# One nine-column root on GpSimd, and the routing stages of each sequence moved one step earlier

## What was changed

One power instruction replaces two: its first eight columns are the mean squares of sequence b, its ninth the variance of sequence b-1. Scaling, residual sum and statistics of a sequence move into the step of its mean squares, normalization, logits, routing and placing into one step earlier, and the loop has a step less. VectorE's instructions stand in a new order. ScalarE copies the heads from PSUM in the step of their attention. TensorE's `keep_warm` calls within the tail are gone, the transposes of the normalized rows stand behind the second product of keys and queries, and `attn_values(0)` with its copy moves from behind the tail to its first steps.

```diff
@@ -310,7 +311,7 @@
         b1_ready, affine_ready, memset_done = sem("b1_ready"), sem("affine_ready"), sem("memset_done")
         fin_turned, fin_ready = sem("fin_turned"), sem("fin_ready")
 
-        LAST = NB + 8
+        LAST = NB + 7
@@ -458,34 +459,30 @@
 
             pool.wait_ge(slots_zeroed, 16)
 
-            def head_rms(b):
-
-                pool.wait_ge(ms_ready, b + 1)
-                pool.tensor_tensor(small[:, 4 + b % 2, :], small[:, 2 + b % 2, :], mhalf[:, 0:NH],
-                                   ALU.pow).then_inc(rms_ready, 1)
-
-            def norm2(b):
-                pool.wait_ge(var2_ready, b + 1)
-                pool.tensor_tensor(rstd2[:, b % 2:b % 2 + 1], veps2[:, b % 2:b % 2 + 1], mhalf[:, 0:1],
-                                   ALU.pow).then_inc(rstd2_ready, 1)
-
-            def scatter(b):
+            def roots(b):
+                lo, hi = (0 if b < NB else NH), (NH + 1 if b > 0 else NH)
+                if b < NB:
+                    pool.wait_ge(ms_ready, b + 1)
+                if b > 0:
+                    pool.wait_ge(var2_ready, b)
+                pool.tensor_tensor(roots_of[:, b % 2, lo:hi], under_root[:, b % 2, lo:hi], mhalf[:, lo:hi],
+                                   ALU.pow).then_inc(roots_ready, 1)
+
+            def scatter(b, k):
 
                 pool.wait_ge(dest_ready, b // 2 + 1)
-                for k in range(TOP_K):
-                    pool.indirect_dma_start(
-                        out=slots_dram[:, :],
-                        out_offset=bass.IndirectOffsetOnAxis(ap=dest[:, b, k:k + 1], axis=0),
-                        in_=xn2[:, b % 8, :], in_offset=None,
-                        bounds_check=SLOTS - 1, oob_is_err=False).then_inc(scattered[b % 8], 16)
+                pool.indirect_dma_start(
+                    out=slots_dram[:, :],
+                    out_offset=bass.IndirectOffsetOnAxis(ap=dest[:, b, k:k + 1], axis=0),
+                    in_=xn2[:, b % 8, :], in_offset=None,
+                    bounds_check=SLOTS - 1, oob_is_err=False).then_inc(scattered[b % 8], 16)
 
             for i in range(LAST):
-                if 2 <= i < NB + 2:
-                    head_rms(i - 2)
-                if 3 <= i < NB + 3:
-                    norm2(i - 3)
+                if 2 <= i < NB + 3:
+                    roots(i - 2)
                 if 7 <= i < NB + 7:
-                    scatter(i - 7)
+                    scatter(i - 7, 0)
+                    scatter(i - 7, 1)
 
 
             pool.wait_ge(gath_zeroed, 1)
@@ -675,21 +672,24 @@
                     nc.scalar.copy(w1_hi[:, c, :], w1_raw[:, c, :]).then_inc(w1_hi_ready, 1)
 
             for i in range(LAST):
-                if 2 <= i < NB + 2:
-                    heads_from_psum(i - 2)
                 if i < NB:
                     decays(2 * i)
                 if i + 1 < NB:
                     query_blocks(2 * i + 2)
                 if i < NB:
                     decays(2 * i + 1)
-                if 4 <= i < NB + 4:
-                    copy_xn2T(i - 4)
+                if 1 <= i < NB + 1:
+                    heads_from_psum(i - 1)
+                if 3 <= i < NB + 3:
+                    copy_xn2T(i - 3)
                 if i + 1 < NB:
                     v_with_ones(i + 1)
 
-                if NB + 1 <= i <= NB + 2:
-                    ffn_weight(i - NB - 1)
+                if i == NB + 1:
+                    ffn_weight(0)
+                    copy_vT(0)
+                if i == NB + 2:
+                    ffn_weight(1)
                 if i == NB + 4:
                     ffn_weight(2)
                     w1_first(0)
@@ -698,7 +698,6 @@
             nc.scalar.activation(wtop[:, :, 0], wtop[:, :, 1], ACT.Exp).then_inc(topexp_ready, 1)
             ffn_weight(4)
             ffn_weight(5)
-            copy_vT(0)
 
 
 
@@ -1034,13 +1033,13 @@
 
             def mean_square(b):
                 need("den2", "ss")
-                vec.scalar_tensor_tensor(out=small[:, 2 + b % 2, :], in0=den2, scalar=HEAD_EPS, in1=ss,
+                vec.scalar_tensor_tensor(out=under_root[:, b % 2, 0:NH], in0=den2, scalar=HEAD_EPS, in1=ss,
                                          op0=ALU.mult, op1=ALU.add).then_inc(ms_ready, 1)
 
             def scale_heads(b):
-                dve.wait_ge(rms_ready, b + 1)
+                dve.wait_ge(roots_ready, b + 1)
                 vec.tensor_tensor(yh[:, :, :], heads_out[:, b % 2, :, 0:HD],
-                                  small[:, 4 + b % 2, :].unsqueeze(2).to_broadcast([P, NH, HD]),
+                                  roots_of[:, b % 2, 0:NH].unsqueeze(2).to_broadcast([P, NH, HD]),
                                   ALU.mult).then_inc(yh_ready, 1)
 
             def add_heads(b):
@@ -1058,14 +1057,15 @@
 
             def var2(b):
                 need("bag2")
-                vec.tensor_scalar(veps2[:, b % 2:b % 2 + 1], bag2[:, b % 2, 1:2], LN_EPS, None,
+                vec.tensor_scalar(under_root[:, (b + 1) % 2, NH:NH + 1], bag2[:, b % 2, 1:2], LN_EPS, None,
                                   ALU.add).then_inc(var2_ready, 1)
 
             def norm2(b):
-                dve.wait_ge(rstd2_ready, b + 1)
+                dve.wait_ge(roots_ready, b + 2)
                 if b >= 8:
                     dve.wait_ge(scattered[b % 8], 32 * (b // 8))
-                vec.tensor_scalar(xn2[:, b % 8, :], xres[:, b, :], bag2[:, b % 2, 0:1], rstd2[:, b % 2:b % 2 + 1],
+                vec.tensor_scalar(xn2[:, b % 8, :], xres[:, b, :], bag2[:, b % 2, 0:1],
+                                  roots_of[:, (b + 1) % 2, NH:NH + 1],
                                   ALU.subtract, ALU.mult).then_inc(xn2_ready, 1)
 
 
@@ -1146,65 +1146,63 @@
             dve.wait_ge(router_in, 32)
             for i in range(LAST):
 
-                one = 2 <= i < NB + 2
-                two = 3 <= i < NB + 3
-                route = i % 2 == 0 and 6 <= i < NB + 6
-                place = i % 2 == 1 and 7 <= i < NB + 7
-                jr, jp = (i - 6) // 2, (i - 7) // 2
+                now = 2 <= i < NB + 2
+                route = i % 2 == 1 and 5 <= i < NB + 5
+                place = i % 2 == 0 and 6 <= i < NB + 6
+                jr, jp = (i - 5) // 2, (i - 6) // 2
                 if 0 < 2 * i - 1 < 2 * NB:
                     weigh(2 * i - 1)
-                if 4 <= i < NB + 4:
-                    norm2(i - 4)
-                if route:
-                    add_router_bias(jr)
-                if one:
+                if now:
                     sum_squares(i - 2)
-                if route:
-                    largest(jr)
-                if one:
                     den_1(i - 2)
-                if two:
-                    scale_heads(i - 3)
-                if route:
-                    largest_at(jr)
-                if one:
                     den_2(i - 2)
                 if i + 1 < NB:
                     query_blocks(2 * i + 3, (0, 1))
-                if one:
+                if now:
                     den_3(i - 2)
-                if two:
-                    add_heads(i - 3)
+                if route:
+                    add_router_bias(jr)
+                if now:
+                    mean_square(i - 2)
+                if route:
+                    largest(jr)
+                if place:
+                    rank_1(jp)
+                if i < NB:
+                    weigh(2 * i)
+                if route:
+                    largest_at(jr)
+                if place:
+                    rank_2(jp)
+                if i + 1 < NB:
+                    query_blocks(2 * i + 3, (2,))
                 if route:
                     chosen_no(jr)
-                if i < NB:
-                    weigh(2 * i)
-                if one:
-                    mean_square(i - 2)
+                if place:
+                    slot_1(jp)
+                if i + 1 < NB:
+                    query_blocks(2 * i + 3, (3,))
                 if route:
                     chosen_mask(jr)
-                if two:
-                    stats2(i - 3)
                 if place:
-                    rank_1(jp)
-                if i + 1 < NB:
-                    query_blocks(2 * i + 3, (2, 3))
+                    slot_2(jp)
+                if 3 <= i < NB + 3:
+                    norm2(i - 3)
+                if now:
+                    scale_heads(i - 2)
                 if route:
                     both_masks(jr)
-                if place:
-                    rank_2(jp)
-                if two:
-                    aggr2(i - 3)
+                if now:
+                    add_heads(i - 2)
                 if route:
                     seen_1(jr)
-                if place:
-                    slot_1(jp)
-                if two:
-                    var2(i - 3)
+                if now:
+                    stats2(i - 2)
                 if route:
                     seen_2(jr)
-                if place:
-                    slot_2(jp)
+                if now:
```

(29 more changed lines are left out.)

## The computation

```python
# first layer, attention, per head
C = qk * D
normalizer = jnp.maximum(jnp.abs(C.sum(-1, keepdims=True)), jnp.exp(-max_log_D))
h = C / (normalizer + EPS) @ v
...
h = h * rsqrt(mean(square(h), axis=-1) + 1e-06)      # per head
x = x + h
...
# first layer, mixture of experts, on _layernorm(x)
logits = xf @ gate_w + gate_b
topk_p, topk_i = jax.lax.top_k(jax.nn.softmax(logits, axis=1), TOP_K)
rank = jnp.cumsum(mask.astype(jnp.int32), axis=0)
slot = jnp.where(mask & (rank <= C), rank - 1, C)
...
xin = x_pad[idx]
h = relu(einsum('ecd,edh->ech', xin, w1) + b1)
out = einsum('ech,ehd->ecd', h, w2) + b2
```

## Where the time went without the edit

| what | value |
|---|---|
| median of 3 runs | 461.16 us (460.91 to 463.29) |
| profiled execution: its own time, its span | 461.6 us, 459.2 us |
| busy share: TensorE, VectorE, ScalarE, GpSimd | 91%, 77%, 61%, 40% |
| granted TensorE clock, 80 to 129 us and 129 to 156 us | 0.93 and 0.68 |
| GpSimd root of eight columns (L464) | x16, mean 1.666 us |
| GpSimd root of one column (L469) | 0.54 us, mostly |
| VectorE waiting for L469, 80 to 129 us | 1.9 us in all, 6 times, longest 0.7 us |
| last scatter issued by GpSimd (L476) | starts at 147.50 us |
| load of the first slots issued (L363) | 150.78 us |
| first matmul of the experts (L1743) | 156.28 us |

### One profiled run, no edit

One profiled execution on the slowest core, in us unless ns is written; L12 is line 12 of the kernel. 1 busy time (PEld: TensorE's weight loads), 2 busy tenths in 40 slices (PEclk: granted clock), 3 DMA queues, 4 the chain that ended last, 5 costly groups with the idle time before them and its releaser, 6 DMA issues.

```text
span 459.2 us, 8268 instructions
## 1 busy us (share of the span) xinstructions
PE 417.8 (91%) x2505; PEld 336.6 (73%) x2505; DVE 354.4 (77%) x1168; ACT 278.8 (61%) x687; POOL 182.1 (40%) x189
## 2 busy tenths in 40 slices
PE   5969999999999999999999999888888789899994
PEld 1536667777645699999999998366776678879773
DVE  6764899999867386766757774269998799889885
ACT  1558788888313556756756663336776387778670
POOL 5210336777886000000000000588876367466520
PEclk9988999999856999999999999979999999999999
DMA  8996050111000425546365430221100000000014
GB/s 267 330 355 219 8 183 25 48 47 40 28 31 18 150 93 176 186 136 216 131 198 163 142 102 29 86 78 46 36 16 1 1 1 1 0 0 0 2 44 138
DMA packets 34135, 43.32 MB, mean 94 GB/s; under 512 B 4802, under 2 KB 28990, under 8 KB 34096
## 3 DMA queue, kind: packets, MB, share of 16 engines
q1 hardware_dynamic: 28768, 34.94, 23.8%
q0 software_dynamic: 3728, 7.86, 5.1%
q10 hardware_dynamic: 1600, 0.05, 0.2%
HBM read 34.46 MB, written 11.53 MB: 100 GB/s over the span
## 4 chain that ended last, share of the span: by engine, by line
PE 40%; DVE 17%; POOL 13%; issue 12%; SPq 8%; ACT 7%; DMA 2%; DVEq 0%; POOLq 0%; ACTq 0%
POOL gath L499 6%; PE bank L1515 5%; PE bank L1743 5%; PE bank L1744 4%; PE bank L1745 4%; DVE w_lo L1142 3%; SPq L346 3%; PE bank L1762 2%; PE bank L1763 2%; PE bank L1761 2%; POOL small L464 2%; POOL rstd L516 2%; PE bank L1612 2%; SPq L342 2%; PE bank L1903 2%
## 5 line engine op out<-in xcount | busy, mean ns | idle before, releaser
L499 POOL DMA_INDIRECT gath<-experts_dram,dest x32 | 34.0, 1063 | 149.1 <-DMA experts_dram<-y_sb 141.2
L1612 PEld LDWEIGHTS bank<-v_aug,scratch 128*128 128x128 f32 x256 | 32.8, 191 | 17.1 <-DVE scratch L948 8.9
L464 POOL TENSOR_TENSOR small<-small,mhalf 128x8 f32<-128x8 f32 x16 | 26.7, 1666 | 43.9 <-DVE small L1037 43.8
L1743 PE MATMUL bank<-xT_hi,w_hi 128*128 128x320 f32 x128 | 41.0, 320 | 2.1 <-issue 1.1
L726 ACT ACTIVATE h_ring<-bank,b_cur 128x320 f32<-128x320 f32 x64 | 32.9, 528 | 13.1 <-PE bank L1745 11.8
L510 POOL TENSOR_TENSOR hg_lo<-xnT,hg_hi 128x512 fp32r<-128x512 f32 x24 | 31.1, 1301 | 23.5 <-ACT hg_hi L765 23.5
L1761 PE MATMUL bank<-h_hi,w_hi 128*128 128x320 f32 x128 | 40.3, 315 | 0.0
L1763 PE MATMUL bank<-h_lo,w_hi 128*128 128x320 f32 x128 | 39.5, 309 | 0.0
L1745 PE MATMUL bank<-xT_hi,w_lo 128*128 128x320 f32 x128 | 39.5, 309 | 0.0
L1744 PE MATMUL bank<-xT_lo,w_hi 128*128 128x320 f32 x128 | 39.5, 309 | 0.0
L1762 PE MATMUL bank<-h_hi,w_lo 128*128 128x320 f32 x128 | 39.5, 309 | 0.0
(11 more groups left out here) (215 smaller groups left out, 1272.4 us busy)
## 6 DMA issues: line engine op xcount, KB each, us to landing
w_raw<-in_L_ffn_w SPq DMA_DIRECT2D x16, 1024.0 KB, 5.6
slots_dram<-zero_row POOLq DMA_DIRECT2D x1, 2560.0 KB, 14.6
ctxT<-in_ctx_T SPq DMA_DIRECT2D x4, 512.0 KB, 8.9
ctx_tok<-in_ctx SPq DMA_DIRECT2D x4, 512.0 KB, 10.8
xin<-slots_dram SPq DMA_DIRECT2D x8, 256.0 KB, 5.1
experts_dram<-y_sb SPq DMA_DIRECT2D x8, 256.0 KB, 4.7
xres<-in_x SPq DMA_DIRECT2D x3, 512.0 KB, 6.4
wraw<-in_qweights_T SPq DMA_DIRECT2D x6, 256.0 KB
```

The costliest lines, as they stand in the source:

```text
L464: pool.tensor_tensor(small[:, 4 + b % 2, :], small[:, 2 + b % 2, :], mhalf[:, 0:NH], ALU.pow).then_inc(rms_ready, 1)
L499: pool.indirect_dma_start(out=gath[:, b % 4, k, :], out_offset=None, in_=experts_dram[:, :], in_offset=bass.IndirectOffsetOnAxis(ap=dest[: ...
L1612: ins = mm(bank[4 + b % 2][:, hh * HA:(hh + 1) * HA], cmat[:, u % 2, h, :], v_aug[:, b % 2, hh, :], start=True, stop=True)
L1743: mm(dst, w1_hi[:, c, fs], xT_hi[:, c, :], start=(c == 0), stop=False)
```

## Expected

The prediction took TensorE and VectorE, both full between 80 and 129 us, to bound the loop, and the tail to be a chain. Loop +2, tail -1.6 and clock +1 gave about +1.5 us: 462.6 us, range 456.0 to 467.5 us.

## On the chip

Change in run time: +2.6%.

The changed kernel is slower: 475.19 us (median of 4 runs, 472.50 to 484.77) against 462.23 us before (4 runs, 460.91 to 463.90). The ratio is 1.0259, with a 95% interval of 1.0188 to 1.0330. The run of 484.77 us, at a lower clock, does not enter the ratio. The profiled execution took 474.19 us, with a span of 472.5 us.

A forecast was written before the change was run, and what follows sets the result against it.

The forecast's parts named there:

- What holds the loop: Loop, 80 to 129 us: TensorE (48.56 of 49.00 us busy) and VectorE (45.94) are both full; GpSimd is not.
- The price and the count of dependent pairs: VectorE in the loop: dependent neighbours cost some 0.13 us per pair; eight more pairs in two steps, about 1 us.
- the loop's term: Loop over some ten routing steps: 4 us lost to VectorE's new order, less 1.9 us, so 2 us slower.
- The credit of 1.9 us: Loop: VectorE waits 1.9 us in all for its second root, the most the merged root can give back.
- The router's bias stopping VectorE until the logits are there: Loop: the router's bias, now ahead of the mean square, can stop VectorE until logits arrive; no size of its own.
- The tail: After the loop: last normalization about when it was; without warming matmuls the 9.1 us behind it become 7.5, 1.6 gained.
- TensorE's clock at the experts' start: Just before the experts: TensorE, its attention values done early, may idle; priced as 1 us of lower clock.
- The sum: Whole kernel: +2 us loop, -1.6 us tail, +1 us clock, about +1.5 us, giving 462.6 us.

## Afterwards

### Why the prediction was wrong

The prediction was 462.6 us, with a range of 456.0 to 467.5 us; the change measured 475.19 us against 462.23 us. The main cause is VectorE's new order. The loop over the sequences is held by VectorE, and the change makes more of its instructions start only after the one ahead has ended: in two steps 20 against 8. In every second step the scaling of the heads, the residual sum, the statistics, their aggregate and the variance stand behind one another, each needing the one before it. Moving these five instructions together in every step of the kernel before, with no other edit, gave 20 such places too and made it 470.57 us where that kernel took 464.31 us, and its nine routed steps (steps 7 to 15 of the loop) 54.24 us long, against 47.80 us before the change and 53.83 us after it.

**What holds the loop: right.** The forecast said that VectorE and TensorE are both full between 80 and 129 us. After the change VectorE is still full (45.98 of 49 us), and TensorE is not any more (44.96 us).

**The price and the count of dependent pairs: right; the loop's term: mis-sized, and this is the step that failed.** The forecast priced a pair at 0.13 us, counted eight more pairs in two steps, and put the loop at 4 us lost, less 1.9 us for the second root that VectorE no longer waits for: +2 us. The loop measured +11.2 us. The forecast left out the split copies and the loop's first steps, and took a credit that was not there. Its own sum was low as well: eight pairs at 0.13 us over its ten steps are 5.2 us, not 4 us. In the trace a pair costs 0.11 to 0.12 us, and of the twelve more places without overlap in two steps eight are such pairs. Over the nine routed steps that is an estimate of 4.1 us. The other four are no data dependences and were not priced: two of the copies of query blocks (32 partitions, 128 elements) in each step, which stood in a pair and now stand singly between other instructions, overlap with neither neighbour. At the same price they are some 2.1 us more, an estimate, and both together are close to the 6.0 us measured. The Trainium skill, page "VectorE: DVE Perf Modes", section "Two Vector instructions with no wait between them", says that an instruction whose operands start at another quadrant of 32 partitions than the previous ones starts only when all earlier ones have finished; the trace agrees, a copy at 109.61 us lasting 0.22 us with the next start at 109.84 us.

The credit of 1.9 us was a misreading of a total. Up to 119 us VectorE waited for the second root for 0.6 us only. The loop's last product of scores and decays starts at 118.34 us, so the rest of the 1.9 us belongs to the tail. And the change did not end that wait: in the loop the normalization starts 0.03 us behind the end of the second root before, and 0.04 us behind the end of the merged root after:

```profile
103.26 0.54 POOL L469 TENSOR_TENSOR rstd<-veps,mhalf 128x1 f32<-128x1 f32 x1
...
103.83 0.47 DVE L1068 TENSOR_SCALAR xn<-xres,bag,rstd 128x256 f32<-128x256 f32 x1 [0.15 <-POOL rstd L469]
```

```profile
102.79 1.83 POOL L468 TENSOR_TENSOR roots_of<-under_root,mhalf 128x9 f32<-128x9 f32 x1 [1.54 <-DVE under_root L1036]
...
104.66 0.41 DVE L1067 TENSOR_SCALAR xn<-xres,bag,roots_of 128x256 f32<-128x256 f32 x1
```

So the nine routed steps lost 6.0 us (0.67 us each), with nothing against it.

**The loop's first steps: not priced.** The forecast spoke of "some ten steps of routing" and left out the steps ahead of them. Steps 3 to 6 lost 4.6 us. There the dependent pairs cost as well: moving the five instructions together in the kernel before cost 1.8 us in these steps. And, with no routing work yet to stand in, VectorE waits up to 0.8 us for the root, which the change puts in series within a step: cutting the root to one column gave 1.7 us back here. It left the nine routed steps at 53.64 us, though 1.2 us of slower copies on VectorE hide a part of its gain there. The remaining 1.1 us, by difference, fit the normalization and routing work that the change brings into these steps a step earlier; that was not measured by itself.

**The router's bias stopping VectorE until the logits are there: did not happen in the loop.** From 50 us to the last product of scores and decays, at 130.4 us, no wait of VectorE on TensorE shows. Two waits for logits, 1.8 us in all, stand in the tail, where the kernel before has one of 2.5 us.

**The tail: right in size, its reason not shown.** The forecast had the last normalization at about its old distance and the stretch behind it 1.6 us shorter, at 7.5 us. It came 1.2 us sooner behind the loop's last product of scores and decays (13.86 against 15.03 us), and the stretch from it to the last destination went from 9.05 to 7.57 us. The forecast's reason was that the warming matmuls are gone from between. No run took these out alone, and in two kernels that keep them the stretch was shorter still: 6.08 us with the five VectorE instructions moved together in the kernel before, and 5.44 us with VectorE's whole new order there (and TensorE's transposes moved as in the change). TensorE's granted clock differed: 1.00 in the last (142 to 148 us), 0.50 over the whole stretch in the changed kernel (144 to 152 us). How much each did stays open.

**TensorE's clock at the experts' start: right in kind, too small.** The forecast gave 1 us; from the first expert matmul into the experts' second product the changed kernel took 9.8 us, 2.4 us more than before. With the first attention values put back behind the tail, TensorE had no gap ahead of the experts, and the stretch was 7.4 us again. In the changed kernel the early expert matmuls took 0.47 us, with the values back 0.31 us. In all six kernels profiled the gap and the loss go together: 8.6 to 9.8 us behind gaps of 2.29 to 3.44 us, 7.4 us without one. The Trainium skill, page "TensorE: Matmul & The Clock Gate", section "Part 1: The HAM clock gate", says that the array's clock follows how busy the engine has been; the trace agrees, with a granted clock of 0.50 (1.2 GHz) from 166 to 170 us after an idle gap of 2.29 us, and 1.00 (2.4 GHz) over the same stretch where no gap stood ahead.

**The sum** was therefore off by the loop's term, +11.2 us for +2 us, with 1.4 us of the clock beside it; the tail gave 1.0 us more than forecast. Two differences between the profiled runs stay open: 0.9 us ahead of the loop's first product of scores and decays and 1.4 us behind the experts, in code that the change does not touch. Among the six kernels profiled these stretches took 35.0 to 38.9 us and 174.5 to 177.1 us, so both may be a spread of runs; this was not tested.

### What to carry to other kernels

On an engine that holds a loop, order is work: count how many instructions start only after their predecessor ended, in the old order and in the new, over one whole period, and price each at the difference in start-to-start distance (here 0.11 to 0.12 us). A shorter pipeline can take from such an engine the independent instructions that filled those places, so the latency it saves must be worth more than the gaps it opens in every step. A wait read from a window's total is a credit only for the part of the window where it acts.

### What the runs showed of the hardware beyond that

A copy of query blocks on VectorE (32 partitions, 128 elements) takes 0.22 us, and sometimes 0.42 us while GpSimd issues a scatter. Its timeline in the kernel with the root cut to one column:

```profile
100.90 1.03 POOL L476 DMA_INDIRECT slots_dram<-xn,dest  x1 [0.19 <-issue]
...
101.11 0.22 DVE L937 TENSOR_SCALAR scratch<-xnT 32x128 f32<-32x128 f32 x1
101.34 0.17 DVE L1092 CAST topi<-top_i 128x4 f32<-128x4 uint32 x1
101.54 0.42 DVE L937 TENSOR_SCALAR scratch<-xnT 32x128 f32<-32x128 f32 x1
101.98 0.19 DVE L1096 TENSOR_TENSOR pick<-expert_no,topi 128x32 f32<-128x32 f32 x1
```

The second copy takes 0.42 us in the scatter's course, the first, earlier in it, 0.22 us. The slow copies in this kernel began 0.62 to 0.65 us behind the start of a scatter of 1.03 or 1.04 us, and ended 0.02 to 0.03 us behind its end. Before and after the change no copy takes more than 0.224 us, though before it some run beside a scatter too. A shorter root moved the scatters relative to the copies. So taking time from GpSimd can slow VectorE, by when the scatters then run. Why these copies wait was not tested.
